# Last stage of a fused two-layer kernel: the rest products of half of the groups read high and low parts stacked in one operand

### What is the reference?

```python
def layer1(x, w1, b1, w2, b2):                  # x: 64 x 1024 x 14 x 14, float32
    padded = jnp.pad(x, ((0, 0), (0, 0), (1, 1), (1, 1)))
    shifts = [x] + [padded[:, :, r + 1:r + 1 + h, c + 1:c + 1 + w]
                    for r in (-1, 0, 1) for c in (-1, 0, 1) if (r, c) != (0, 0)]
    per_g = jnp.concatenate(shifts, axis=1).reshape(b, 64, 9 * 16, h, w)   # 144 rows a group
    hdn = jax.nn.relu(jnp.einsum('bmchw,mdc->bmdhw', per_g, w1) + b1)      # 64 x (128 x 144)
    dx = jnp.einsum('bmdhw,mcd->bmchw', hdn, w2) + b2                      # 64 x (16 x 128)
    return x + dx
```

### What does the change do?

The groups of an octet are divided into two sets. `SETS[0]` (groups 0, 3, 4, 7) has one block in its rest; `SETS[1]` (1, 2, 5, 6) has two. The rests of `SETS[1]` stay three matmuls on `v_hi` and `v_lo`. For `SETS[0]` a new operand `stack` holds in each pair of blocks the high part of the block in one and its low part in the other, with the same weights in both, so that two matmuls take the place of three (the product of low by low comes in as well). To make it, transfers copy the eight blocks from the window `x_win` twice, to their place and to that of the neighbour block; ScalarE issues one half of a step's transfers and SyncE the other, first in its step. GpSimd copies the result into `stack` (rounded to float32r), and VectorE makes the low parts in place with two operations a step. TensorE waits for that ahead of the rests of `SETS[0]` of octet 0. The third window tile's normalisation on ScalarE and the low parts on VectorE move to the start of the step.

```diff
-ORDER = (0, 2, 4, 6, 1, 3, 5, 7)
+ORDER = (0, 3, 4, 7, 1, 2, 5, 6)
+SETS = (ORDER[:4], ORDER[4:])
...
+        def copy_blocks(engine, u, copies):
+            if u >= 2:
+                engine.wait_ge(stack_done, u)
+            for q, j in sorted(enumerate(SETS[0]), key=lambda of: (of[0] + 1) % 2):
+                t, block = (q + 1) % 2, (j + group_blocks(j)[1][0]) % OCT
+                engine.wait_ge(hi_done, 3 * u + t + 2)
+                src = slice(block * GC, block * GC + GC)
+                for copy in copies:
+                    to = block ^ copy
+                    engine.dma_start(blocks_at(u)[to * GC:to * GC + GC, :, :], x_win[src, u % 2, t:t + 2, :])\
+                        .then_inc(block_in[u % 2], 16)
...  SyncE
+            copy_blocks(sync, 0, (0, 1))
+            sync.wait_ge(block_in[0], 128)
             load_window(2)
...
+                if step + 2 < STEPS:
+                    copy_blocks(sync, step + 2, (1,))
                 if step >= 1:
                     store(step - 1, 0)
...
+                    sync.wait_ge(block_in[step % 2], 128 * (step // 2 + 2))
                     load_window(step + 4)
...  GpSimd
+                pool.wait_ge(mix_done, 4 * u + 4)
+                pool.wait_ge(block_in[u % 2], 128 * (u // 2 + 1))
+                nc.gpsimd.tensor_copy(two_rows_of_tiles(stack, 0, 2, place(u)[1]), as_rows_of_tiles(blocks_at(u)))\
+                    .then_inc(copy_done, 1)
...  ScalarE
-                    for t in range(2):
+                    for t in range(WT):
                         relu_and_hi(step + 2, t)
+                    copy_blocks(act, step + 2, (0,))
                 evict(step, 0)
                 evict(step, 2)
-                if ahead:
-                    relu_and_hi(step + 2, 2)
...  VectorE
+            def stack_low(u):
+                dve.wait_ge(copy_done, u + 1)
+                for o in range(2):
+                    at = two_rows(stack, o, place(u)[1], NB)
+                    ins = nc.vector.scalar_tensor_tensor(at, at.bitcast(F32), pv("low"), as_rows(blocks_at(u)[:, o, :]),
+                                                         op0=ALU.mult, op1=ALU.add)
+                ins.then_inc(stack_done, 1)
...
             for t in range(WT):
                 window_sum(2, t)
+            for u in range(2):
+                stack_low(u)
...
                 if ahead:
-                    lo(step + 2, 0)
+                    for t in range(WT):
+                        lo(step + 2, t)
                 evict(step, 1)
-                if ahead:
-                    lo(step + 2, 1)
                 evict(step, 3)
...
                     for t in range(1, WT):
                         window_sum(step + 3, t)
+                if ahead:
+                    stack_low(step + 2)
...  TensorE
-                for n, (w, side) in enumerate(((w_hi, v_hi), (w_lo, v_hi), (w_hi, v_lo))):
-                    for q in range(4):
-                        j, tile = 2 * q + odd, o + (q + 1) % 2
+                steps = ((w_hi, v_hi), (w_lo, v_hi), (w_hi, v_lo)) if two else ((w_hi, stack), (w_lo, stack))
+                for n, (w, side) in enumerate(steps):
+                    for q, j in enumerate(SETS[two]):
+                        tile = o + (q + 1) % 2
...
-                rest_products(step, 0, 0)
+                rest_products(step, 0, 1)
                 if step >= 1:
                     pe.wait_ge(comb_done, 4 * step)
-                rest_products(step, 0, 1)
+                pe.wait_ge(stack_done, min(step + 2, STEPS))
+                rest_products(step, 0, 0)
```

More of the change, by code:

```diff
@@ L51 @@
 STEPS = PASSES * CHUNKS
-ORDER = (0, 2, 4, 6, 1, 3, 5, 7)
-PAIRS_WRAPPED = ((2, 4), (3, 5))
+ORDER = (0, 3, 4, 7, 1, 2, 5, 6)
+SETS = (ORDER[:4], ORDER[4:])
+PAIRS_WRAPPED = ((3, 4), (2, 5))
 BANKS = 8
@@ L86 @@
 for _name, _n in (("b1", MT), ("g1", MT), ("be1", MT), ("b2", MT), ("g2", MT), ("be2", MT),
-                  ("b3", KT), ("g3", KT), ("be3", KT), ("rs", 1), ("hid_b", GROUPS), ("out_b", KT)):
+                  ("b3", KT), ("g3", KT), ("be3", KT), ("rs", 1), ("hid_b", GROUPS), ("out_b", KT), ("low", 1)):
     PARAMS[_name] = (_at, _at + _n)
@@ L1038, in layer1 @@
         v_hi, v_lo = v[:, 0, :, :], v[:, 1, :, :]
+        stack_rows = 2 * (RING + 1) + 1
+        stack = sb("d_stack", [P, stack_rows, ROWP], F32R)
+        blocks = sb("d_blocks", [P, 2, COLS], F32)
+        block_in = [sem(f"d_block_in{s}") for s in range(2)]
+        copy_done, stack_done = sem("d_copy_done"), sem("d_stack_done")
         x_win, y_win, h = early.x_win, early.y_win, early.h
@@ L1068, in group_at, with hid @@
             return step // CHUNKS * WPP + pos // OCT * OCT + ORDER[pos % OCT]
-        def hid(o, j):
-            return banks[(j % 2 == o) * 4 + j // 2][:, 0:COLS]
+        def hid(j):
+            return banks[(j in SETS[1]) * 4 + j // 2][:, 0:COLS]
         def acc(o, half):
@@ L1083, in wait_sums, with as_rows_of_tiles, blocks_at @@
             engine.wait_ge(second_done, 4 * step + 2 * o + half + 1)
+        def as_rows_of_tiles(a):
+            return a.rearrange("p t (r n) -> p t r n", r=2)
+        def blocks_at(u):
+            return h[:, HB - 2:HB, :] if u == 1 else blocks
+        def copy_blocks(engine, u, copies):
[9 more added lines that the diff above has]
+                        .then_inc(block_in[u % 2], 16)
         def as_rows(a):
@@ L1165, in _ @@
                                                          [[2 * (P - GC), OCT], [2, GC], [1, 2]])).then_inc(sk_in, 16)
+            sync.wait_ge(block_in[1], 128)
             load_window(3)
@@ L1189, in _ @@
         def _(pool):
-            for ring in (v_hi, v_lo):
-                nc.gpsimd.memset(ring[:, 0:v_rows:RING + 1, NB:NB + ROW].bitcast(F32), 0.0).then_inc(zeros_done, 1)
+            for ring, rows in ((v_hi, v_rows), (v_lo, v_rows), (stack, stack_rows)):
+                nc.gpsimd.memset(ring[:, 0:rows:RING + 1, NB:NB + ROW].bitcast(F32), 0.0).then_inc(zeros_done, 1)
                 nc.gpsimd.memset(ring[:, :, 0:NB].bitcast(F32), 0.0).then_inc(zeros_done, 1)
@@ L1202, in mix @@
                                           two_rows_of_tiles(ring[half], tile, 2, r)).then_inc(mix_done, 1)
-            pool.wait_ge(zeros_done, 6)
+            pool.wait_ge(zeros_done, 9)
             for u in range(STEPS):
                 pool.wait_ge(hi_done, 3 * u + 3)
+                if u >= 1:
+                    pool.wait_ge(copy_done, u)
                 mix(v_hi, u, 4 * u)
@@ L1232, in _ @@
                     relu_and_hi(u, t)
+            copy_blocks(act, 1, (0, 1))
             def evict(step, pos, cols=slice(0, COLS)):
@@ L1237, in evict @@
                 k = group_at(step, pos)
-                nc.scalar.activation(h[:, n % HB, cols], hid(pos // OCT, k % OCT)[:, cols], ACT.Relu,
+                nc.scalar.activation(h[:, n % HB, cols], hid(k % OCT)[:, cols], ACT.Relu,
                                      bias=pv("hid_b")[:, k:k + 1]).then_inc(h_act, 1)
@@ L1316, in evict @@
                 k = group_at(step, pos)
-                nc.vector.tensor_scalar(h[:, n % HB, :], hid(pos // OCT, k % OCT), pv("hid_b")[:, k:k + 1], 0.0,
+                nc.vector.tensor_scalar(h[:, n % HB, :], hid(k % OCT), pv("hid_b")[:, k:k + 1], 0.0,
                                         ALU.add, ALU.max).then_inc(h_dve, 1)
@@ L1331, in _ @@
                 evict(step, 5)
-                if ahead:
-                    lo(step + 2, 2)
                 evict(step, 7)
@@ L1351, in _, with rest_products @@
             upper, lower = slice(0, P // 2), slice(P // 2, P)
-            def rest_products(step, o, odd):
+            def rest_products(step, o, two):
                 p, r, _ = place(step)
-                for n, (w, side) in enumerate(((w_hi, v_hi), (w_lo, v_hi), (w_hi, v_lo))):
-                    for q in range(4):
-                        j, tile = 2 * q + odd, o + (q + 1) % 2
+                steps = ((w_hi, v_hi), (w_lo, v_hi), (w_hi, v_lo)) if two else ((w_hi, stack), (w_lo, stack))
+                for n, (w, side) in enumerate(steps):
+                    for q, j in enumerate(SETS[two]):
+                        tile = o + (q + 1) % 2
                         dr, dc = SHIFTS[shift_of(p * WPP + o * OCT + j, 2 * p + tile == KT)]
                         rows = slice(q * QUARTER, (q + 1) * QUARTER)
[L1361 to L1364, removed]
+                        ins = nc.tensor.matmul(hid(j), w[p % 2][rows, WPP + 2 * o + two, :],
+                                               two_rows(side[rows], tile if two else o, r + dr, NB + NB * dc),
+                                               start=o == 0 and n == 0, stop=o == 1 and n == len(steps) - 1)
+                        if o == 1 and n == len(steps) - 1:
                             ins.then_inc(first_done, 1)
@@ L1371, in main_products @@
                 for n, (w, side) in enumerate(((w_hi, v_hi), (w_lo, v_hi), (w_hi, v_lo))):
```

(38 more changed lines are left out.)

### Where does the old version spend its time?

How to read it: one execution, slowest core, us unless ns; L and a number is a source line. 1 busy time by engine, 2 the same in 40 slices (tenths; PEclk the granted TensorE clock), 3 DMA queues, 4 the chain that set the end, 5 groups by cost and what they waited for, 6 DMA issues and landing times.

```text
span 2768.7 us, 56700 instructions
## 1 busy us (share of the span) xinstructions
PE 2703.1 (98%) x22528; PEld 2250.3 (81%) x22528; DVE 2022.7 (73%) x2976; ACT 1472.8 (53%) x2446; POOL 677.3 (24%) x589
## 2 busy tenths in 40 slices
PE   8999799997999799999999999999999999999999
PEld 8999699997999677887787778777877887777777
DVE  5555677666556788877778877777877787777775
ACT  4443422215666555656555655565555655555564
POOL 0000554530000322232222223222322232223221
PEclk9999999999999899999999999999999999999999
DMA  6554000003565655555555455555555555555552
GB/s 234 192 192 141 35 1 1 1 1 121 186 225 205 199 191 171 172 179 164 168 183 189 165 170 172 179 164 186 180 175 167 169 179 167 167 166 172 177 161 75
DMA packets 250485, 425.18 MB, mean 154 GB/s; under 512 B 17160, under 2 KB 247560, under 8 KB 250120
## 3 DMA queue, kind: packets, MB, share of 16 engines
q1 hardware_dynamic: 250248, 421.93, 45.9%
HBM read 319.09 MB, written 102.78 MB: 152 GB/s over the span
## 4 chain that ended last, share of the span: by engine, by line
PE 65%; DMA 1%; SPq 0%; DVE 0%; issue 0%; DVEq 0%
PE d_bank L1372 38%; PE d_bank L1444 13%; PE d_bank L1361 12%; PE d_bank L1385 3%; DMA coef_spill<-coef 0%; DMA y<-y_spill 0%; SPq L1164 0%; DVE y L1317 0%; SPq L1134 0%; DVE y L1272 0%; DVE d_y_res L1287 0%; SPq L1146 0%; DVE d_v L1279 0%; SPq L1115 0%; DVE d_res L1300 0%
## 5 line engine op out<-in xcount | busy, mean ns | idle before, releaser
L1372 PE MATMUL d_bank<-d_v,d_w_hi 128*128 128x448 f32 x3360 | 988.5, 370 | 2.5 <-ACT y L1238 1.7
L1238 ACT ACTIVATE y<-d_bank,par 128x448 f32<-128x448 f32 (+1 forms) x1008 | 559.3, 590 | 525.0 <-PE d_bank L1361 272.7
L1317 DVE TENSOR_SCALAR y<-d_bank,par 128x448 f32<-128x448 f32 x896 | 580.8, 680 | 349.4 <-PE d_bank L1372 212.5
L1201 POOL CAST d_v<-d_v 64x896 fp32r<-64x896 f32 x448 | 502.1, 1121 | 1296.7 <-ACT y L1222 1267.0
L1372 PEld LDWEIGHTS d_bank<-d_v,d_w_hi 128*128 128x128 f32 x3360 | 631.5, 188 | 91.6 <-issue 34.9
L1372 PE MATMUL d_bank<-d_v,d_w_lo 128*128 128x448 f32 x1680 | 616.0, 367 | 0.0
L1444 PE MATMUL d_bank<-y,d_w_out 128*32 128x224 f32 x7168 | 364.7, 355 | 2.9 <-DVE y L1317 0.4
L1361 PE MATMUL d_bank<-d_v,d_w_hi 32*128 32x448 f32 x3584 | 333.7, 401 | 16.1 <-DVE d_v L1279 16.1
L1372 PEld LDWEIGHTS d_bank<-d_v,d_w_lo 128*128 128x128 f32 x1680 | 315.9, 188 | 25.0
L1444 PEld LDWEIGHTS d_bank<-y,d_w_out 128*32 128x32 f32 x7168 | 210.6, 109 | 151.5 <-ACT y L1238 69.5
L1272 DVE SCALAR_TENSOR_TENSOR y<-y,coef 128x448 f32<-128x448 f32 x336 | 291.3, 894 | 9.3 <-DMA y<-y_spill 9.2
(11 more groups left out here) (123 smaller groups left out, 3269.1 us busy)
## 6 DMA issues: line engine op xcount, KB each, us to landing
y<-x_dram SPq DMA_DIRECT2D x84, 672.0 KB, 5.0
y<-y_spill SPq DMA_DIRECT2D x84, 672.0 KB, 6.4
y_spill<-c_y SPq DMA_DIRECT2D x28, 1792.0 KB, 6.3
d_x_res<-xr_dram SPq DMA_DIRECT2D x112, 448.0 KB, 6.1
out_dram<-d_res SPq DMA_DIRECT2D x224, 224.0 KB, 2.0
a_x<-x_dram SPq DMA_DIRECT2D x26, 1792.0 KB, 7.0
d_y_res<-y_spill SPq DMA_DIRECT2D x112, 112.0 KB
y<-x_dram SPq DMA_DIRECT2D x28, 448.0 KB, 3.7
```

What stands on the lines that cost most here:

```text
L1201: nc.gpsimd.tensor_copy(two_rows_of_tiles(ring[half], WT, 2, r), two_rows_of_tiles(ring[half], tile, 2, r)).then_inc(mix_done, 1)
L1238: nc.scalar.activation(h[:, n % HB, cols], hid(pos // OCT, k % OCT)[:, cols], ACT.Relu, bias=pv("hid_b")[:, k:k + 1]).then_inc(h_act, 1)
L1317: nc.vector.tensor_scalar(h[:, n % HB, :], hid(pos // OCT, k % OCT), pv("hid_b")[:, k:k + 1], 0.0, ALU.add, ALU.max).then_inc(h_dve, 1)
L1372: ins = nc.tensor.matmul(hid(o, j), w[p % 2][:, o * OCT + j, :], two_rows(side, tile, r + dr, NB + NB * dc), start=o == 1 and n == 0, stop ...
```

### How fast was the old version?

| | before |
|---|---|
| median of 3 runs | 2765.66 us |
| profiled execution, its own time | 2770.43 us |
| its span in the profile | 2768.7 us |
| TensorE busy | 2703.1 us (98%) |
| VectorE busy | 2022.7 us (73%) |
| ScalarE busy | 1472.8 us (53%) |
| GpSimd busy | 677.3 us (24%) |
| GpSimd's copy into mixed tiles, 64x896 (448 of them) | 1121 ns each |
| VectorE's window sum, 128x448 (336 of them) | 894 ns each |
| from 960 to 1420 us: TensorE busy | 459.68 of 460 us |
| from 960 to 1420 us: VectorE busy | 365.80 of 460 us |
| from 960 to 1420 us: DMA share | 0.54 |

### What did the forecast say?

The prediction took TensorE to bound the last stage. From 2765.7 us it took 50 us for the rounds, added 3 us for VectorE's work and 14 us for the stage's start, giving 2733 us, range 2714 to 2760 us.

### Did it help?

The edit saved 1.1% of the run time.

| | before | after |
|---|---|---|
| median | 2768.55 us (4 runs) | 2738.05 us (4 runs, 2735.67 to 2741.81) |
| ratio, 95% interval | | 0.9889 (0.9864 to 0.9913) |
| span of the profiled execution | 2768.7 us | 2734.1 us |
| first rest of the last stage at | 935.57 us | 931.82 us |
| from there to the end | 1833.1 us | 1802.3 us |

The kernel is 30.5 us faster. In the two traces the last stage is 30.8 us shorter: the 111 steps behind the first are 0.388 us shorter each in the mean, which is 43 us, and the first step is 12.3 us longer. Steps are measured from one second-layer phase to the next; the phase starts are in the timeline.

A forecast was written before the change was run, and what follows sets the result against it.

The forecast's parts named there:

- TensorE bounds the last stage, and two of twelve rounds of rests go in each step: Last stage: TensorE is busy 459.68 of 460 us, so each matmul round taken away is time won.
- The size of that gain: Last stage, 112 steps: two rounds of 0.21 to 0.25 us fewer a step save 46 to 56 us, taken as 50.
- VectorE holds the new work, barely with a weight split; 3 us for the run: Each step: VectorE's two added operations take 1.3 to 1.8 us and fit its idle time; 3 us charged.
- The strongest way to the other side: Each step: late transfer, copy and VectorE chain delays evictions 0.6 us; costs 67 us, total 2797 us; chance of slower 0.12.
- What the copy itself takes: Each step: GpSimd's copy takes about 1.1 us and ends before VectorE gets to it.
- The start of the stage costs 14 us once: Last stage's start: TensorE, at the second rests near 936.9, waits for the stack until about 951, losing 14 us.
- the delay of the third window's load behind the block transfers: Last stage's start: the load for the third window's sums starts some 2 us later, behind the block transfers.
- The sum: Whole kernel: 2765.7 - 50 + 3 + 14 = 2733 us.

### Why was the prediction right, and which terms were off?

**TensorE bounds the last stage, and two of twelve rounds of rests go in each step.** Right, and this is the main cause of the measured outcome. A round of four rest matmuls costs TensorE about as much as one matmul on all 128 rows (0.20 us from one start to the next, both), although each of the four uses 32 rows, so one round less per octet is time won. The mean step fell from 16.284 to 15.896 us. With the third round put back alone, and everything else of the change kept, it was 16.293 us again and the kernel took 2780.8 us.

**The size of that gain.** The prediction took 50 us, from 0.21 to 0.25 us a round in 112 steps. It was 43 us: 0.388 us a step, or 0.194 us a round, and 1 us of it is not the rounds', as the kernel before still lost 0.9 us in the step behind its first. Six rounds over their whole stretch (1.52 us, 0.25 each) hold a changeover to the next kind of matmul that stays when a round goes; six rounds became five, and the stretch went from 1.52 to 1.31 us. Even the lower bound of 0.21 us was a little high. This is the term that was most wrong: 7 us of gain too much.

**VectorE holds the new work, barely with a weight split; 3 us for the run.** Right, with more room than thought, and for a reason only half seen. In the steady steps TensorE still has no wait. In the first three of the four passes six steps are 16.0 us long among neighbours of 15.80 to 15.90 us, about 1 us in all; they are steps of a weight split. (The steps of the last pass are 16.04 us long, and were 16.43 us before; a part of the main products uses 64 rows there, in both kernels.) In the step from 1026.58 to 1042.58 us, for one, VectorE's 1.21 us of low weights pushed the evictions to 1026.48, 0.1 us ahead of the second layer instead of 0.5, and the second layer took 3.46 us instead of 3.26:

```profile
1025.35 1.21 DVE L154 TENSOR_TENSOR d_w_lo<-d_w_raw,d_w_hi 128x1024 fp32r<-128x1024 f32 x1
1026.48 2.45 DVE L1367 TENSOR_SCALAR y<-d_bank,par 128x448 f32<-128x448 f32 x4
```

The room comes from the moves within the step. They fill VectorE's wait of 1.88 us for its first eviction, as the prediction said. They also take GpSimd's work out of the window sums' way, which it did not say: a window sum took 0.69 us in the mean, and 0.89 us before. With the moves alone undone the kernel took 2844.2 us and 16.77 us a step. The strongest way to the other side that the prediction named, evictions late by 0.6 us a step and 2797 us, is thus what this change would have met without them, and at a higher price. But it would not have come through a late chain of transfer, copy and stacking, as the prediction had it, since VectorE waited for the stack once in that run. It came through VectorE's own time and its overlap with GpSimd, about 0.5 us a step, and in many steps through window loads that landed late behind the block transfers, for which VectorE waited 42.5 us in all. What the copy itself takes was put at 1.1 us; it was 1.35 us in the mean, and did not matter: in a steady step it ended at 1212.8 us and the stacking began at 1214.39.

The Trainium skill says in "SBUF — State Buffer", section "SBUF: two separate sides", that a VectorE operation with two SBUF inputs and a GpSimd operation that reads SBUF take a shared pair of ports as an exclusive lock: the one that starts first holds it for its whole instruction. The traces agree: two window sums, which have two SBUF inputs each, took 1.27 us together with GpSimd idle and 2.62 us with its copies of 1.21 us under way, while an eviction, whose input lies in a bank, took 0.69 us both beside GpSimd's work and without it. Not every overlap costs: window sums that began between two of GpSimd's copies took 0.68 us.

**The start of the stage costs 14 us once.** Near in size, but in part by luck, as two errors went against each other: 12.3 us net. The wait itself was longer than the 14 us forecast, 16.6 us until 949.87 us. The forecast put its end at 951 us, which looks near, but the stage began 3.75 us earlier in this trace than in that of the kernel before; counted from the first rest the forecast is 15.43 us and the measured end 18.05 us. What the prediction left out went the other way: 2.5 us are waits that the first step had before and no longer has, and a part of the rest comes back in two rounds less and in fewer matmuls at the lower clock (TensorE worked at a granted clock of 0.50 for about 7 us of the first step before, and for about 5 us of it after). The term that was too small is the delay of the third window's load behind the block transfers, put at 2 us: the sums that need it ended 10.8 us after the first rest before the change and 15.6 us after it now. The path, too, was named incompletely. The prediction saw VectorE's order, with the third window's sums ahead of the stack. That order accounts for about 2 us: with the stack put first alone, the wait was 14.5 us. Most of the wait that is left follows the queue of the first transfers in the traces. SyncE takes 11.4 us to issue the first window's eight, 6.1 us of it for the first one, GpSimd stands for them, and the second window's mixed tiles stand behind. With the first step reading no stack at all, TensorE still waited 9.8 us for those tiles, and only 2.8 us of the 12.3 us were won. With the stack first and the transfers shared between SyncE and ScalarE the wait was 12.1 us, and 2.6 us of the 12.3 us were won. No run took the queue away whole, so what it costs in all is not shown.

**The sum.** Forecast: -50 + 3 + 14, that is 33 us off 2765.7. Measured in the traces: -43 + 12, with the 1 us of the weight splits inside the 43, that is 30.8 us, and 30.5 us between the medians. The gain's miss of 7 us was offset for a part by the charges of 3 us and 14 us, of which 1 us and 12.3 us came true. The measured median is 5 us above the forecast of 2733 us; 2.9 us of that are in the median of the kernel before, which rose from 2765.66 to 2768.55 us with its fourth run.

### What carries over to other kernels?

When four small-contraction matmuls share a round, count rounds, not rows: packing a second operand (here the low part) into the unused rows takes away a whole round of a saturated TensorE. New work on the other engines was free here, where each still had idle time in the step, but where it stood decided what it cost (nothing, or 0.87 us a step): place operations of VectorE with two SBUF inputs where GpSimd is idle, and issue ahead of the work that would fill a wait. The first step of this pipeline had no slack, so look at each in-order queue there, the issuing one too: a wait put in one place stalls all that is queued behind it.

### What did the runs show of the hardware that was not expected?

- Issuing a transfer of 56 KB from 16 partitions to 16 others costs the issuing engine 0.6 us (the median, on SyncE and on ScalarE), but the first one of the stage cost 6.08 us. The issues of the block transfers in the kernel after, by queue, and SyncE's timeline at the start and in a step:

```profile
L1109 SPq DMA_DIRECT2D d_blocks<-y x448: 515/605/6077, 925.7 to 2686.2; - x150
L1109 ACTq DMA_DIRECT2D d_blocks<-y x440: 514/600/2002, 949.8 to 2685.9; - x147
```

```profile
925.75 11.38 SPq L1109 DMA_DIRECT2D d_blocks<-y  x8
...
1506.29 2.74 SPq L1109 DMA_DIRECT2D d_blocks<-y  x4
```

  The three numbers are the shortest, the median and the longest in ns. The long one stands behind the loads for the residual and the spill of the coefficients in the same queue. Nor is it peculiar to block transfers: in the kernel before, the first issue behind the same loads was a window load, and it took 3.58 us, where the next one took 0.48 us. Whether the loads ahead hold it was not tried.

```profile
931.65 3.58 SPq L1115 DMA_DIRECT2D y<-x_dram  x1
935.28 0.48 SPq L1115 DMA_DIRECT2D y<-y_spill  x1
```

  The Trainium skill says in "DMA: Bandwidth & Descriptors", section "Rules for kernel authors", that spreading transfers over issuers saves sequencer issue time only; the sharing out of the first transfers, which took 2.4 us off the wait ahead of the first stacked rests, fits that and does not prove it.

- The stages ahead of the last, whose code is the same, ended at different times: the last stage's first rest stood at 931.82 to 942.17 us in six executions of the changed kernels. In the stage before, matmuls of 448 columns started 0.2025 us apart in one execution (of the kernel after: at 899.81 and, 56 matmuls on, at 911.15) and 0.2068 us apart in another (of the kernel before: 899.67 and 911.25), both at a granted clock of 1.00. The last stage does not follow this: its mean step is 15.896 us behind the faster of the two and 15.901 us behind the slower one, in the changed kernel and in the one whose first step reads no stack. So differences of a few us between two kernels are to be read inside the last stage. Why the stage before runs at two speeds is not known.
